# The last two tiles of a gated cross-attention with a table FFN: transposes, order and engines at the end

### What is the reference?

```python
def reference(x, ctx_2048, g_xattn, g_ffn, ...):
    def attention(x, cond, Wq, bq, Wkv, bkv, Wp, bp):   # 16 heads of 16
        q = x @ Wq + bq; k, v = split(cond @ Wkv + bkv)
        q = fake_quant_int8(q / sqrt(16)); k = fake_quant_int8(k); v = fake_quant_int8(v)
        attn = softmax(einsum('bhqd,bhkd->bhqk', q, k))  # all 1024 rows against all 1024 keys
        attn = fake_quant_uint8(attn)                    # per row, scale = max / 255
        return reshape(einsum('bhqk,bhkd->bhqd', attn, v)) @ Wp + bp
    def ffn(x, lut, gate_idx, up_idx, down_idx):         # weights are lut[idx], 256 -> 688 -> 256
        h = silu(x @ lut[gate_idx].T) * (x @ lut[up_idx].T)
        return h @ lut[down_idx].T
    x = x + tanh(g_xattn[0]) * attention(layernorm(x), ctx_2048, ...)
    x = x + tanh(g_ffn[0]) * ffn(layernorm(x), ...)
    return x                                             # (4, 256, 256) float32
```

### What does the change do?

The last two units are transposed by one DMA each. The second LayerNorm of the seventh tile is begun one unit earlier on DVE. After the last unit TensorE multiplies two units with V, runs 24 small matmuls into a scratch bank, and then takes the seventh tile's FFN in other portions: two of six chunks of gate and up before the last four P·V units, one between them and the transposes of the output, one before the projection, two after it, and four of the down chunks before the eighth tile's rows are transposed; the last two down chunks come after the eighth tile's first two gate-and-up chunks. The seventh tile's down products have another PSUM bank. The Newton steps, the normalised rows and the gate products of the eighth tile run on DVE, with the tanh in a buffer of its own.

```diff
@@ -72,6 +72,7 @@
     WARM = 60
     LAG = 6
     TOUCH = 6
+    TAIL_TOUCH = 24
 
     with ExitStack() as ctx:
         def sb(name, shape, dt):
@@ -168,6 +169,8 @@
 
         gate_and_up = [vT[:, 0, 2 * i * GU_W:2 * (i + 1) * GU_W].rearrange("p (a n) -> p a n", a=2) for i in range(2)]
         hT = vT[:, 1, 0:FCH * P]
+
+        hT_last = spread[0][:, IC - 2 * FCH * P:IC].bitcast(fp32)
         bias_row = vT[0:1, 0, 0:2 * C]
         bias_rest = vT[0:1, 0, 2 * C:4 * C]
 
@@ -196,7 +199,7 @@
             qproj_ready qz_ready q_step quant_step qparts_ready
             scores_ready bias_ready probs_ready pv_ready
             o_step onorm_ready oT_ready oT_stored attn_ready x1_ready ln_step magic_ready newton_step
-            yn_ready yT_ready yT_stored
+            yn_ready yT_ready yT_stored last_landed last_newton last_gated last_h_ready
             gate_up_ready gate_up_stored tanh_ready gated_ready h_ready down_ready res_ready stored""".split()
         s = {n: sem(n) for n in names}
         probsT_landed = [sem(f"probsT_landed{i}") for i in range(NPAIR)]
@@ -241,6 +244,9 @@
             if u < 2 or u == TRIPLE:
                 return None
             return u - 2 if u < TRIPLE else u - 3
+
+        def down_bank(p):
+            return S[0][:, 0:C] if p == NT - 2 else B[:, 0:C]
 
         def decode_bank(i):
             return S[2][:, (i % 2) * 2 * C:(i % 2 + 1) * 2 * C]
@@ -296,6 +302,14 @@
                     sp.wait_ge(s["pv_ready"], 2 * (p - NPAIR + 1))
                 sp.dma_start_transpose(probsT[p % NPAIR].rearrange("p j b n -> p (j b) n"),
                                        probs[p % NPAIR].rearrange("p j n -> p (j n)")).then_inc(probsT_landed[p % NPAIR], 16)
+
+            def transpose_last(u):
+                p, j = divmod(u, 2)
+                i = p % NPAIR
+                sp.wait_ge(s["probs_ready"], u + 1)
+                if j == 0:
+                    sp.wait_ge(s["pv_ready"], 2 * (p - NPAIR + 1))
+                sp.dma_start_transpose(probsT[i][:, j, :, :], probs[i][:, j, :]).then_inc(s["last_landed"] if j else probsT_landed[i], 16)
 
             def keep_indices(m):
                 sp.wait_ge(s["idx16_ready"], m + 1)
@@ -327,7 +341,9 @@
                 transpose_v(m)
             for u in range(NU):
                 t, h = divmod(u, H)
-                if u % 2:
+                if u >= NU - 2:
+                    transpose_last(u)
+                elif u % 2:
                     transpose_probs(u // 2)
                 if u in SPREADS:
                     spread_indices(*SPREADS[u])
@@ -503,11 +519,8 @@
             pool.wait_ge(s["xn_ready"], NT)
             for u in range(NU):
                 beside(u)
-            for p in (NT - 2, NT - 1):
-                if p == NT - 1:
-                    newton(p)
-                for g in range(FG):
-                    gate_times_up(p, g)
+            for g in range(FG):
+                gate_times_up(NT - 2, g)
 
         @block.scalar
         def _(act):
@@ -606,14 +619,16 @@
             def store_gate_up(p, g, bank):
                 n = FG * p + g
                 act.wait_ge(s["gate_up_ready"], n + 1)
-                if n >= 2:
+                if n > FG * (NT - 1) + 1:
+                    act.wait_ge(s["last_h_ready"], n - 1 - FG * (NT - 1))
+                elif n >= 2:
                     act.wait_ge(s["h_ready"], n - 1)
-                if p and g == 0:
+                if p and p < NT - 1 and g == 0:
                     act.wait_ge(s["down_ready"], p)
-                gu = gate_and_up[n % 2]
+                gu, h = gate_and_up[n % 2], hT if p < NT - 1 else hT_last
                 nc.scalar.copy(gu[:, :, :].rearrange("p a b -> p (a b)"), bank).then_inc(s["gate_up_stored"], 1)
                 act.wait_ge(s["gate_up_stored"], n + 1)
-                nc.scalar.activation(hT[:, g * GU_W:(g + 1) * GU_W], gu[:, 0, :], ACT.Tanh, scale=0.5).then_inc(s["tanh_ready"], 1)
+                nc.scalar.activation(h[:, g * GU_W:(g + 1) * GU_W], gu[:, 0, :], ACT.Tanh, scale=0.5).then_inc(s["tanh_ready"], 1)
 
             def beside(u):
                 t, h = divmod(u, H)
@@ -640,10 +655,10 @@
                 exp_unit(u)
                 beside(u)
             store_yT(NT - 2)
-            for g in range(FG):
+            store_gate_up(NT - 2, 0, S[0][:, 0:2 * GU_W])
+            store_oT(NT - 1)
+            for g in range(1, FG):
                 store_gate_up(NT - 2, g, S[g][:, 0:2 * GU_W])
-                if g == 1:
-                    store_oT(NT - 1)
             store_yT(NT - 1)
             for g in range(FG):
                 store_gate_up(NT - 1, g, S[g][:, 2 * GU_W:4 * GU_W])
@@ -782,9 +797,30 @@
                     nc.vector.tensor_scalar(rs[0][:, :].bitcast(i32), bits2[:, :], -1.0, float(0x5F3759DF), ALU.mult,
                                             ALU.add).then_inc(s["magic_ready"], 1)
 
+            def invert_std2(p):
+
+                dve.wait_ge(s["magic_ready"], p + 1)
+                n = 0
+                for i in range(3):
+                    a, b = rs[i], rs[i + 1]
+                    chain(nc.vector.tensor_scalar(nt1[:, :], a[:, :], a[:, 0:1], var2[:, 0:1], ALU.mult, ALU.mult), "last_newton", n + 1)
+                    chain(nc.vector.tensor_scalar(nt2[:, :], nt1[:, :], -0.5, 1.5, ALU.mult, ALU.add), "last_newton", n + 2)
+                    chain(nc.vector.tensor_scalar(b[:, :], a[:, :], nt2[:, 0:1], None, ALU.mult), "last_newton", n + 3)
+                    n += 3
+                dve.wait_ge(s["yT_ready"], p)
+                nc.vector.tensor_scalar(yn[:, :], x_sb[:, p, :], mv2[:, 0:1], rs[3][:, 0:1], ALU.subtract, ALU.mult).then_inc(s["yn_ready"], 1)
+
+            def gate_times_up(p, g):
+                n = FG * p + g
+                gu, h = gate_and_up[n % 2], hT_last[:, g * GU_W:(g + 1) * GU_W]
+                dve.wait_ge(s["gate_up_stored"], n + 1)
+                chain(nc.vector.tensor_tensor(gu[:, 1, :], gu[:, 0, :], gu[:, 1, :], ALU.mult), "last_gated", g + 1)
+                dve.wait_ge(s["tanh_ready"], n + 1)
+                nc.vector.scalar_tensor_tensor(h, h, 1.0, gu[:, 1, :], ALU.add, ALU.mult).then_inc(s["last_h_ready"], 1)
+
             def result(p):
                 dve.wait_ge(s["down_ready"], p + 1)
-                nc.vector.scalar_tensor_tensor(x_sb[:, p, :], B[:, 0:C], tg2h[:, :], x_sb[:, p, :], ALU.mult, ALU.add).then_inc(s["res_ready"], 1)
+                nc.vector.scalar_tensor_tensor(x_sb[:, p, :], down_bank(p), tg2h[:, :], x_sb[:, p, :], ALU.mult, ALU.add).then_inc(s["res_ready"], 1)
 
             def beside(u):
                 t, h = divmod(u, H)
@@ -798,7 +834,7 @@
                 if t and h == RESID:
                     residual(t - 1)
                     guess_rstd2(t - 1, 0)
-                if t and h == RESID + 1:
+                if t and h == (RESID + 1 if t < NT - 1 else RESID):
                     guess_rstd2(t - 1, 1)
                 i = u - DEC + HOTS
                 if 0 <= i < NP:
@@ -834,7 +870,11 @@
             residual(NT - 1)
             guess_rstd2(NT - 1, 0)
             guess_rstd2(NT - 1, 1)
+            invert_std2(NT - 1)
+            gate_times_up(NT - 1, 0)
             result(NT - 2)
+            gate_times_up(NT - 1, 1)
+            gate_times_up(NT - 1, 2)
             result(NT - 1)
 
         @block.tensor
@@ -922,7 +962,10 @@
             def times_v(u):
                 t, h = divmod(u, H)
                 p, j = divmod(u, 2)
-                pe.wait_ge(probsT_landed[p % NPAIR], 16 * (p // NPAIR + 1))
+                if u == NU - 1:
+                    pe.wait_ge(s["last_landed"], 16)
+                else:
+                    pe.wait_ge(probsT_landed[p % NPAIR], 16 * (p // NPAIR + 1))
                 if u == 0:
                     pe.wait_ge(s["vint_landed"], 16 * CC)
                 if h == 0 and t:
@@ -977,9 +1020,12 @@
 
             def down(p, chunks):
                 for c in chunks:
-                    if c % FB == 0:
+                    if c % FB == 0 and p < NT - 1:
                         pe.wait_ge(s["h_ready"], FG * p + c // FB + 1)
-                    last = nc.tensor.matmul(B[:, 0:C], hT[:, c * P:(c + 1) * P], wd[:, c, :], start=(c == 0), stop=(c == FCH - 1))
+                    elif c % FB == 0:
+                        pe.wait_ge(s["last_h_ready"], c // FB + 1)
+                    h = hT if p < NT - 1 else hT_last
+                    last = nc.tensor.matmul(down_bank(p), h[:, c * P:(c + 1) * P], wd[:, c, :], start=(c == 0), stop=(c == FCH - 1))
                 if FCH - 1 in chunks:
                     last.then_inc(s["down_ready"], 1)
 
@@ -1066,27 +1112,34 @@
                 if u >= LAG and late:
                     times_v(u - LAG)
 
-            last_tile = NT - 1
-            pe.wait_ge(s["probs_ready"], NU)
-            transpose_y(last_tile - 1)
-            pe.wait_ge(s["yT_stored"], last_tile)
-            for g in range(FG):
```

(40 more changed lines are left out.)

### What did one profiled run look like?

The page is one execution under the profiler, slowest core; times in us unless marked ns, Lnnn a source line. Parts: engine busy times, 40 slices in busy tenths (PEclk is TensorE's granted clock), DMA queues, the critical chain, the costliest instruction groups (busy, mean ns, idle before and its releaser), DMA issues. The chain is left out here.

```text
span 335.4 us, 7192 instructions
## 1 busy us (share of the span) xinstructions
PE 249.2 (74%) x2672; PEld 172.3 (51%) x2672; DVE 236.4 (70%) x477; ACT 207.9 (62%) x386; POOL 166.9 (50%) x329
## 2 busy tenths in 40 slices
PE   7993037778136479698997799699699699887765
PEld 7651015455123246376565467367457457557664
DVE  2799456999426799788897698499499569770200
ACT  1345039756316476778796799589679569872212
POOL 1566801989408244782672384275365243343635
PEclk9998555655557557679999999999999879997979
DMA  7868999999979968869999999999999979985000
GB/s 282 281 205 211 201 220 184 199 195 179 221 141 215 184 126 127 127 119 165 175 201 181 184 174 194 178 165 190 197 140 190 215 133 200 171 155 113 2 16 16
DMA packets 166406, 56.79 MB, mean 169 GB/s; under 512 B 161378, under 2 KB 164580, under 8 KB 165604
## 3 DMA queue, kind: packets, MB, share of 16 engines
q1 hardware_dynamic: 164704, 55.15, 88.5%
q10 hardware_dynamic: 1668, 1.18, 1.1%
HBM read 13.85 MB, written 2.11 MB: 48 GB/s over the span
## 5 line engine op out<-in xcount | busy, mean ns | idle before, releaser
L582 ACT ACTIVATE work<-S,ebias 128x1024 uint16<-128x1024 f32 x128 | 141.9, 1111 | 78.6 <-DVE ctxT_sb L754 63.9
L754 DVE TENSOR_SCALAR_CACHE_REDUCE ctxT_sb<-S 128x1024 f16<-128x1024 f32 x128 | 152.7, 1218 | 33.6 <-PE S L918 33.1
L918 PE MATMUL S<-keysT,qT 64*128 64x512 f16 x256 | 56.9, 444 | 46.2 <-DMA qT<-qparts 29.1
L452 POOL TENSOR_TENSOR vT<-vT 128x256 f32<-128x256 f32 x24 | 17.5, 727 | 70.7 <-ACT vT L614 70.7
L918 PEld LDWEIGHTS S<-keysT,qT 64*128 64x128 f16 x256 | 12.4, 95 | 66.7 <-ACT work L582 24.0
L745 DVE TENSOR_SCALAR marks<-spread,group_sb 128x1280 bf16<-128x1280 bf16 (+3 forms) x60 | 34.5, 616 | 7.3 <-issue 4.8
L426 POOL TENSOR_TENSOR parts<-parts 128x160 f32<-128x160 f32 (+3 forms) x30 | 15.9, 530 | 29.9 <-ACT parts L591 29.8
L1001 PE MATMUL S<-pickers,marks 128*128 128x48 bf16 (+1 forms) x536 | 24.7, 207 | 4.8 <-DVE marks L745 3.5
L982 PE MATMUL B<-wd,vT 128*128 128x256 f32 x96 | 26.8, 406 | 1.4 <-POOL vT L456 0.7
L1001 PEld LDWEIGHTS S<-pickers,marks 128*128 128x128 bf16 (+1 forms) x536 | 21.9, 113 | 8.5 <-issue 4.2
L973 PE MATMUL B<-yT,wg 128*128 128x128 f32 x144 | 25.7, 302 | 0.2
(11 more groups left out here) (138 smaller groups left out, 420.5 us busy)
## 6 DMA issues: line engine op xcount, KB each, us to landing
spread<-idx_dram SPq DMA_DIRECT2D x2, 1472.0 KB, 10.1
spread<-idx_dram SPq DMA_DIRECT2D x2, 1376.0 KB, 9.7
spread<-idx_dram SPq DMA_DIRECT2D x2, 1280.0 KB, 8.7
idx_dram<-idx SPq DMA_DIRECT2D x3, 344.0 KB, 8.2
ctxT_sb<-ctxT SPq DMA_DIRECT2D x2, 512.0 KB, 4.3
out<-x_sb SPq DMA_DIRECT2D x8, 128.0 KB, 2.4
x_sb<-x SPq DMA_DIRECT2D x1, 896.0 KB, 13.0
wg<-idx SPq DMA_DIRECT2D x1, 688.0 KB, 7.2
```

The costliest lines, as they stand in the source:

```text
L452: pool.tensor_tensor(gu[:, 1, :], gu[:, 0, :], gu[:, 1, :], ALU.mult).then_inc(s["gated_ready"], 1)
L582: nc.scalar.activation(probs[p % NPAIR][:, j, :], score_buffer(u)[:, :], ACT.Exp, bias=ebias[u % 3][:, :], scale=-1.0, accum_out=psum_of_e ...
L754: nc.vector.tensor_scalar(junk[:, u % 2, :], score_buffer(u)[:, :], math.log(PMAX), None, ALU.add, ALU.min, accum_out=ebias[u % 3][:, :]). ...
L918: last = nc.tensor.matmul(score_buffer(u)[:, c * HALF:(c + 1) * HALF], qT[t % 2][c * R:(c + 1) * R, h, :], keysT[c * R:(c + 1) * R, h, :], ...
```

### How long did it take before?

| | before |
|---|---|
| runs | 338.03, 338.39, 341.05 us; median 338.39 |
| profiled execution | 337.15 us, span 335.4 us |
| TensorE matmul (PE) busy | 249.2 us, 74% |
| DVE busy | 236.4 us, 70% |
| ScalarE (ACT) busy | 207.9 us, 62% |
| GpSimd (POOL) busy | 166.9 us, 50% |
| last exponential ends | 302.2 us into the span |
| last result on DVE (before its store) | 332.80 to 333.28 us |

### What was predicted before the run?

No engine's throughput was taken to bound the end, but one chain through the eighth tile, from last transposed probabilities to store. Gains of 4.1, 0.4, 2.4 and 1.3 sum to 8.2 us, from 338.4 to about 330.4, range 327.8 to 334.0.

### Did it help?

Run time went down by 2.9%.

The changed kernel takes 329.89 us (median of 326.7, 329.7, 330.09 and 330.2) against 338.72 us for the kernel before: a ratio of 0.9706, 95% interval 0.963 to 0.9783, 8.8 us faster by the medians. The profiled execution took 330.09 us (337.15 before), its span 328.4 us (335.4 before).

What follows compares the result with a forecast made beforehand.

Steps and rivals of the forecast that it cites:

- Start of the output's normalisation: Last exponential to attention output's normalisation: TensorE no longer late, so it starts at about 306.9 instead of 310.98, 4.1 us gained.
- the landing of the single transposes: Ahead of the last P·V: transposing the last units singly lets the last transpose land at perhaps 305.5 instead of about 306.5.
- The rest of the reading: Ahead of the last P·V: TensorE came late, with 16 gate-and-up matmuls at half clock (3.55 us against 1.89) and 16 more.
- Half of the gate-and-up work: Between the output transposes and the projection: gate-and-up work is halved, 0.4 us gained.
- Newton steps and normalised rows on DVE: Eighth tile's LayerNorm: nine steps of about 0.2 us and one pass of 0.4 make 2.2 us; 2.4 gained.
- FFN of the eighth tile: First gate-and-up matmul to last four down matmuls: 8.1 to 8.9 us instead of 9.7, so 1.3 gained.
- the moved down chunks: In the eighth tile's FFN: down chunks moved there add 1.0 us.
- The strongest way to end slower: Through the end: half-size transposes cost as much as whole ones and clock stays half; about 341 us, chance of slower 0.02.
- the first and third terms: Start of the output's normalisation, 4.1 us gained; Newton steps and normalised rows on DVE, 2.4 us gained.
- the other two: Halved gate-and-up work before the projection, 0.4 us gained; the eighth tile's FFN, 1.3 us gained.

### Why was the prediction right, and which of its steps missed?

The forecast was 330.4 us, from 8.2 us gained in the end, the chain that runs through the eighth tile after the last exponential; the kernel took 329.89. In the traces the end, from the last exponential to the last result, fell from 30.47 to 22.86 us, by 7.6.

The main cause is that the eighth tile's second LayerNorm and gate products left GpSimd for DVE. Put into the kernel before alone, this shortened the end by 4.5 of the 7.6 us (30.47 to 25.96) and the kernel to 333.14 us, a ratio of 0.986. With only the LayerNorm put back on GpSimd in the changed kernel, the end grew by 5.7 us and the kernel took 336.95 us, a ratio of 0.9948 to the kernel before. The other 3.1 us are the new order of TensorE's work, the 24 small matmuls, the seventh tile's earlier LayerNorm and the split transposes together: they took 3.35 us off the stretch to the output's normalisation and 0.69 off the next, and gave back 0.87 to two down chunks of the seventh tile that now stand in the eighth's FFN. Taken out of the changed kernel one at a time, the new order was worth 2.4 us of the end, the small matmuls 1.9 and the split 0.1. These single figures add up to more than 3.1, as without the order, and without the small matmuls, the clock also falls, each time at another place.

- Start of the output's normalisation. The forecast had it at 306.9, a gain of 4.1 us; it came at 308.06, a gain of 2.9, or 3.47 counted from the last exponential. The step that failed is the landing of the single transposes, put at 305.5. It was 307.56: the transpose before them held SyncE's queue until 302.4, the first single one took 1.9 us to issue, and the second began at 304.35, where that issue ended. With the pair put back the stretch was 5.26 us instead of 5.18, so splitting gave 0.1 us. The rest of the reading held: TensorE came late before the change, and now it waits for the landing. With the old order put back, but with the small matmuls and the seventh tile's earlier LayerNorm kept, the stretch took 6.16 us, so 0.98 of the 3.47 us is the new order. The other 2.5 us show in the two traces. Before, the seventh tile's normalised rows were ready 0.97 us after the last exponential, and its first gate-and-up matmul began 1.94 us after it; with the old order put back it began 0.95 us after it, 1.0 us sooner. The first 16 of these matmuls then took 2.05 us at full clock instead of 3.55, the other 1.5. In the new order the landing sets this stretch: without the small matmuls, with TensorE at half clock, it took 5.20 us.
- Half of the gate-and-up work that stood between the output's transposes and the projection is gone: forecast 0.4, measured 0.70 (3.61 to 2.91). With the old order put back this stretch took 3.61 us again.
- Newton steps and normalised rows on DVE: forecast 2.2 us and a gain of 2.4, which by the forecast's own figures (4.5 less 2.2) should have been 2.3; measured 2.7 us (312.74 to 315.47) and 1.92 for the stretch. The steps were mis-sized: the nine took 2.24 us, 0.25 each instead of 0.2, because those with another operand held DVE for 0.21 to 0.27 us and not 0.15, and the rows took 0.49, not 0.4. The forecast also priced the move by instruction times alone, and in the new order these are its smaller part. With the LayerNorm put back on GpSimd the Newton steps waited 2.58 us behind the seventh tile's product, Newton steps and rows took 1.71 us longer, and TensorE's clock fell, which cost 1.4 us in the transposes and the first 16 gate-and-up matmuls.
- FFN of the eighth tile: forecast a gain of 1.3, measured 1.52. From the first gate-and-up matmul to the last four down matmuls it was to take 8.1 to 8.9 us; it took 8.2 (316.42 to about 324.6). The DVE work alone gained 2.39 us here, in part by the full clock, and the moved down chunks took 0.87 back, where the forecast had 1.0. With only the gate products put back on GpSimd this stretch was 1.08 us longer.
- The strongest way to end slower needed half-size transposes that cost as much as whole ones, and half clock through the end. Neither came: a half transpose took 3.2 us against 4.5, and the granted clock was 1.00 throughout.

The terms as forecast make 8.2 and as measured 7.61. The forecast's last sum also slips by 0.2 us, as 338.4 less 8.2 is 330.2. That the kernel came within 0.5 us of 330.4 is in part luck: the first and third terms were 0.6 and 0.5 us too large, the other two 0.3 and 0.2 too small, and the medians differ by 8.8 us, 1.2 more than the end. The part ahead of the end varies by more than that: in eight profiled executions, of eight kernels with nearly the same work there, the last exponential ended between 301.41 and 305.84 us. It went with TensorE's granted clock ahead of the end: up to 299 us this was 0.81 to 0.82 in the five executions where it ended by 303.39, and 0.78 to 0.79 in the three where it ended at 304.82 or later. Why the clock of the loop differs is not shown.

On the sizes of DVE's steps, the Trainium skill ("VectorE: DVE Perf Modes", The TRN2 errata) says that DVE operations from SBUF pay a fixed latency for each instruction, so that many small ones pay it each time. The trace agrees: a 128x1 step held DVE for 0.15 to 0.27 us, one of 128x256 for 0.42 to 0.49. The same section of the Trainium skill times an fp32 add of two tensors by (N+151)/0.96 ns, checked at N of 512 and 2048; an estimate by it for N of 256 is 424 ns. The trace agrees: the product of two such tensors took 0.42 to 0.43 us. The Trainium skill ("GPSIMD Engine Reference", Performance versus the Vector engine) has GpSimd 1.96 times slower than DVE on an fp32 add with N of 2048. Here, with N of 256, the product took 0.73 us on GpSimd and 0.43 on DVE, 1.7 times.

### What carries over to other kernels?

Time a move to another engine by when each engine would be free in the new order, not by the two durations alone: here the wait behind GpSimd's own program (2.58 us) was worth more than its slower instructions (1.71 us). A chain of small operations that TensorE waits for can cost twice, once itself and once as half clock behind the idle time. In this end the clock fell behind idle times of 1.58, 2.94 and 5.37 us ahead of the eighth tile's rows and stayed full behind 1.08 us, so shorten such a gap or fill it with other tiles' matmuls. Before a transfer is split, look at what stands before it in its queue and at how long its issue takes, for the last piece may end when the whole would have.

### What did the runs show of the hardware?

- A DMA transpose of half the size is not half as long: 3.2 us from start to landing for the second half against 4.5 for a whole one, and 1.33 to 1.87 us of issue against 2.20. Two halves in one queue ended at 4.7 us after the last exponential, one whole at 4.6.
- The half clock lasted on when work came back. Without the small matmuls TensorE was busy for 1.67 of 2.20 us at a granted clock of 0.50, and the 8 gate-and-up matmuls behind it still took 1.91 us instead of 0.99.
- The idle time ahead of the last rows' transposes went with the clock after it in three kernels with the same order of TensorE there (the DVE work alone, the old order on a warm engine, the kernel before): 1.08 us of idle and 48 matmuls in 5.62 us; 1.58 us and a clock of 0.54; 2.94 us and a clock of 0.53. These are single profiled executions.
- The end of the last exponential varied by 4.4 us, and went with the mean granted clock of the whole execution: 0.839, 0.826, 0.824, 0.823 and 0.821 with 302.53, 302.33, 301.41, 302.88 and 303.39 us, but 0.809, 0.795 and 0.790 with 304.82, 305.84 and 305.53. The clock up to 299 us, ahead of the end, parts them in the same way (0.81 to 0.82 against 0.78 to 0.79). What makes the clock of the loop differ stays open, as no run was made for it. Times of kernels whose ends are alike can differ by 2 us with it, as the changed kernel and the one with the pair put back did.
